# Softmax scale folded into the q evacuation; the negated row maximum goes straight to the exponential

## The diff under test

The scale is multiplied into q when the projection is copied out of PSUM: as the scale operand of ScalarE's activation for the even units, as the first operation of VectorE's `tensor_scalar` for the odd ones (an added second operation where there is a bias, a `tensor_scalar` in place of `tensor_copy` where there is none). The biases of q in attention 1 are scaled when they are copied, in one more small activation. Keys and values go through the same instructions with 1.0. The scores then come out scaled, the exponential has no scale operand, and the negated maximum is its bias without a second instruction; the `max_raw` semaphore and its wait go.

```diff
             def copy_bias(at):
...
-                act.activation(bias_now[:, 0:6], kv_raw[:, 1024:1030], ACT.Copy).then_inc(bias_copied, 1)
+                act.activation(bias_now[:, 0:G], kv_raw[:, 1024:1024 + G], ACT.Copy, scale=L1.scale)
+                act.activation(bias_now[:, G:G + 2], kv_raw[:, 1024 + G:1030], ACT.Copy).then_inc(bias_copied, 2)
...
                 if L.bias:
-                    act.activation(dst, work[0:L.hd, bank, :], ACT.Identity, bias=bias_now[:, col:col + 1])\
-                        .then_inc(S.act_evac, 1)
+                    act.activation(dst, work[0:L.hd, bank, :], ACT.Identity, bias=bias_now[:, col:col + 1],
+                                   scale=scale).then_inc(S.act_evac, 1)
                 else:
-                    act.activation(dst, work[0:L.hd, bank, :], ACT.Copy).then_inc(S.act_evac, 1)
+                    act.activation(dst, work[0:L.hd, bank, :], ACT.Copy, scale=scale).then_inc(S.act_evac, 1)
...
-                                               bias=neg_max[:, i % 2, g:g + 1], scale=L.scale,
+                                               bias=neg_max[:, i % 2, g:g + 1],
...
         def _(dve):
...
                 if L.bias:
-                    dve.tensor_scalar(dst, work[0:L.hd, bank, :], bias_now[:, col:col + 1], None, ALU.add)\
+                    dve.tensor_scalar(dst, work[0:L.hd, bank, :], scale, bias_now[:, col:col + 1], ALU.mult, ALU.add)\
                         .then_inc(S.dve_evac, 1)
                 else:
-                    dve.tensor_copy(dst, work[0:L.hd, bank, :]).then_inc(S.dve_evac, 1)
+                    dve.tensor_scalar(dst, work[0:L.hd, bank, :], scale, None, ALU.mult).then_inc(S.dve_evac, 1)
...
-                dve.tensor_reduce(neg_max_raw[:, b % 2, :], s, AX.X, ALU.max, negate=True)\
-                    .then_inc(S.max_raw, 1)
-                dve.wait_ge(S.max_raw, it * NB + (b + 1))
-                dve.tensor_scalar(neg_max[:, b % 2, :], neg_max_raw[:, b % 2, :], L.scale, None, ALU.mult)\
-                    .then_inc(S.max_done, 1)
+                dve.tensor_reduce(neg_max[:, b % 2, :], s, AX.X, ALU.max, negate=True).then_inc(S.max_done, 1)
```

More of the change, by code:

```diff
@@ L129, in __init__ @@
         self.scores_done = sem(f"{prefix}_scores_done")
-        self.max_raw = sem(f"{prefix}_max_raw")
         self.max_done = sem(f"{prefix}_max_done")
@@ L255, in build_program @@
         minus_mean = sb("minus_mean", [P, NB])
-        neg_max_raw = sb("neg_max_raw", [P, 2, G])
         neg_max = sb("neg_max", [P, 2, G])
@@ L837, in copy_bias, with evac_projection @@
                 act.wait_ge(kv_loaded, at * 16 + 16)
-                act.activation(bias_now[:, 0:6], kv_raw[:, 1024:1030], ACT.Copy).then_inc(bias_copied, 1)
-            def evac_projection(L, S, dst, bank, done, col):
+                act.activation(bias_now[:, 0:G], kv_raw[:, 1024:1024 + G], ACT.Copy, scale=L1.scale)
+                act.activation(bias_now[:, G:G + 2], kv_raw[:, 1024 + G:1030], ACT.Copy).then_inc(bias_copied, 2)
+            def evac_projection(L, S, dst, bank, done, col, scale):
                 act.wait_ge(S.proj_done, done)
                 if L.bias:
-                    act.activation(dst, work[0:L.hd, bank, :], ACT.Identity, bias=bias_now[:, col:col + 1])\
-                        .then_inc(S.act_evac, 1)
+                    act.activation(dst, work[0:L.hd, bank, :], ACT.Identity, bias=bias_now[:, col:col + 1],
+                                   scale=scale).then_inc(S.act_evac, 1)
                 else:
-                    act.activation(dst, work[0:L.hd, bank, :], ACT.Copy).then_inc(S.act_evac, 1)
+                    act.activation(dst, work[0:L.hd, bank, :], ACT.Copy, scale=scale).then_inc(S.act_evac, 1)
             def evacuate(L, S, it, *uses):
@@ L858, in evacuate @@
                             dst = qT[0:L.hd, g, half * HALF:(half + 1) * HALF]
-                        evac_projection(L, S, dst, L.bank[kind, u], L.projected(it, kind, u), G if kind == "kv" else g)
+                        evac_projection(L, S, dst, L.bank[kind, u], L.projected(it, kind, u),
+                                        G if kind == "kv" else g, 1.0 if kind == "kv" else L.scale)
             def evac_v(L, S, it, g):
@@ L1215, in evacuate @@
                             dst = qT[0:L.hd, g, half * HALF:(half + 1) * HALF]
-                        evac_projection(L, S, dst, L.bank[kind, u], L.projected(it, kind, u), G + 1 if kind == "kv" else g)
+                        evac_projection(L, S, dst, L.bank[kind, u], L.projected(it, kind, u),
+                                        G + 1 if kind == "kv" else g, 1.0 if kind == "kv" else L.scale)
             def evac_v(L, S, it, g):
```

## What the kernel has to compute

```python
# attention 0: head size 96, 4 key/value heads with 4 query heads each, two key sources
scores = jnp.einsum('bkgqd,bksd->bkgqs', q, k) * scale      # scale = 1/sqrt(96)
attn = jax.nn.softmax(scores.astype(jnp.float32), axis=-1)
...
# attention 1: head size 128, 8 key/value heads with 4 query heads each, one key source, biases bq, bkv
# scale = 1/sqrt(128)
```

## Where the time went without the edit

| | |
|---|---|
| median of 3 runs | 1273.1 us (1267.16 to 5874.38) |
| profiled execution, its span | 1270.4 us |
| PE busy | 1179.2 us (93%) |
| DVE, ACT, POOL busy | 646.5, 506.6, 369.8 us |
| chain that ended last, by engine | PE 73%, DVE 15%, ACT 6%, issue 4%, POOL 2% |
| in it, by line | DVE neg_max L1289 5%, DVE neg_max_raw L1286 3%, ACT prob L919 3% |
| L1289, the scaling of the maximum (128x4) | 96 times, 93.7 us busy, mean 976 ns, median 356 ns, 170 to 4601 ns |
| L1286, the maximum itself | 96 times, 83.3 us busy, mean 868 ns |
| L919, the exponential | 384 times, 149.3 us busy, 402 ns each |

### Its profile

The page is one execution under the profiler, slowest core; times in us unless marked ns, Lnnn a source line. Parts: engine busy times, 40 slices in busy tenths (PEclk is TensorE's granted clock), DMA queues, the critical chain, the costliest instruction groups (busy, mean ns, idle before and its releaser), DMA issues.

```text
span 1270.4 us, 15419 instructions
## 1 busy us (share of the span) xinstructions
PE 1179.2 (93%) x5582; PEld 926.3 (73%) x5582; DVE 646.5 (51%) x1107; ACT 506.6 (40%) x1369; POOL 369.8 (29%) x249
## 2 busy tenths in 40 slices
PE   5989998998998999987898998989989899898998
PEld 3766776776776678865777887878878788787774
DVE  5364356357248733377634625446254462544764
ACT  4354265246147523423533515335153351533530
POOL 3142043024024174455412404224042240322340
PEclk9999999999999999998999998999999999999997
DMA  7010010000000121100110101001010010100001
GB/s 242 1 38 25 1 37 25 0 25 25 0 18 1 47 91 61 51 34 1 50 34 33 50 0 50 33 33 50 0 50 33 33 50 0 36 33 1 4 8 67
DMA packets 10325, 43.43 MB, mean 34 GB/s; under 512 B 1300, under 2 KB 1556, under 8 KB 7604
## 3 DMA queue, kind: packets, MB, share of 16 engines
q1 hardware_dynamic: 10292, 42.99, 9.7%
HBM read 40.89 MB, written 2.10 MB: 34 GB/s over the span
## 4 chain that ended last, share of the span: by engine, by line
PE 73%; DVE 15%; ACT 6%; issue 4%; POOL 2%; DMA 0%; DVEq 0%; ACTq 0%; POOLq 0%
PE work L435 13%; PE work L436 13%; PE work L437 13%; PE work L496 5%; DVE neg_max L1289 5%; PE yb L435 4%; PE yb L437 3%; PE yb L436 3%; DVE neg_max_raw L1286 3%; ACT prob L919 3%; PE ov L435 3%; PE ov L437 2%; PE pt L435 2%; PE ov L436 2%; PE pt L437 2%
## 5 line engine op out<-in xcount | busy, mean ns | idle before, releaser
L1089 POOL TENSOR_TENSOR prob<-prob,exp_rcp 128x512 f32<-128x512 f32 (+1 forms) x96 | 127.2, 1325 | 698.3 <-DVE exp_rcp L1263 698.3
L919 ACT ACTIVATE prob<-work,neg_max 128x128 f32<-128x128 f32 (+1 forms) x384 | 149.3, 402 | 149.3 <-DVE neg_max L1289 149.1
L435 PE MATMUL work<-xT_hi,q_hi 128*128 128x512 f32 (+1 forms) x448 | 186.7, 417 | 4.8 <-DVE xT_lo L1352 4.8
L436 PE MATMUL work<-xT_lo,q_hi 128*128 128x512 f32 (+1 forms) x448 | 181.4, 405 | 0.0
L437 PE MATMUL work<-xT_hi,q_lo 128*128 128x512 f32 (+1 forms) x448 | 180.9, 404 | 0.0
L496 PE MATMUL work<-kT,qT 128*128 128x128 f32 (+1 forms) x768 | 128.1, 309 | 1.1 <-DVE qT L1201 0.9
L496 PEld LDWEIGHTS work<-kT,qT 128*128 128x128 f32 (+1 forms) x768 | 114.0, 190 | 13.9 <-issue 1.7
L871 ACT ACTIVATE pT_hi<-pt 128x512 fp32r<-128x512 f32 x128 | 73.5, 600 | 117.6 <-PE pt L506 117.4
L1320 DVE TENSOR_TENSOR oT_lo<-ov,oT_hi 32x128 fp32r<-32x128 f32 (+2 forms) x160 | 67.1, 420 | 89.1 <-ACT oT_hi L877 87.8
L435 PE MATMUL yb<-o_hi,oT_hi 128*128 128x512 f32 x224 | 94.2, 421 | 14.8 <-DVE oT_lo L1320 14.8
L435 PEld LDWEIGHTS work<-xT_hi,q_hi 128*128 128x128 f32 (+1 forms) x448 | 84.5, 189 | 28.0 <-DVE xT_lo L1352 5.5
(11 more groups left out here) (182 smaller groups left out, 2196.0 us busy)
## 6 DMA issues: line engine op xcount, KB each, us to landing
q_raw<-in_l_q SPq DMA_DIRECT2D x8, 1024.0 KB, 4.8
o_raw<-in_l_o SPq DMA_DIRECT2D x8, 1024.0 KB, 4.8
kv_raw<-in_l_kv SPq DMA_DIRECT2D x8, 515.0 KB, 3.3
q_raw<-in_l_q SPq DMA_DIRECT2D x4, 768.0 KB, 4.4
o_raw<-in_l_o SPq DMA_DIRECT2D x4, 768.0 KB, 4.2
qT<-in_ctxT SPq DMA_DIRECT2D x4, 512.0 KB, 6.9
x<-in_x SPq DMA_DIRECT2D x2, 1024.0 KB, 12.2
q_raw<-in_up SPq DMA_DIRECT2D x2, 1024.0 KB, 6.2
```

The source lines that it names most:

```text
L435: pe.matmul(dst, l_hi, r_hi, start=first and k == 0, stop=False)
L436: pe.matmul(dst, l_hi, r_lo, start=False, stop=False)
L919: e = act.activation(prob[:, i % 2, g * L.keys:(g + 1) * L.keys], s[:, g, :], ACT.Exp, bias=neg_max[:, i % 2, g:g + 1], scale=L.scale, acc ...
L1089: pool.tensor_tensor(p, p, exp_rcp[:, b % 2, :].unsqueeze(2).broadcast_to([P, G, L.keys]), ALU.mult)\
```

## A guess before measuring

The prediction took TensorE to bound the kernel, stopped by VectorE where the change acts. It summed 53 us of waits and 5 us of clock to 58 us, leaving 1215 us, range 1196 to 1240.

## Timing with the edit

New time over old: 0.9545, so faster.

The changed kernel takes 1206.9 us (1206.82 to 1207.15), against 1273.7 us before. The ratio, estimated from the fast runs alone, is 0.9545, 95% interval 0.95 to 0.959; the quotient of the two medians, of which that of before takes in one stray run of 5874 us, is 0.948. The medians differ by 66.8 us, the spans of the two profiled executions by 65.4 us.

The account below looks back on a forecast made before the run.

Parts of the forecast that it names:

- How the hold reached TensorE: Attention: scaling of the maximum lasts as long as GpSimd's instruction, delaying exponential and low part; TensorE stands from 929.76 to 933.47.
- The stops: TensorE's waits behind the low parts, 58.6 us in all: 53 us of them should go.
- the eight stops of 3.7 us: TensorE's long wait in eight heads, about 30 of the 41.4 us: should vanish whole.
- four fifths of the 28.6 us of shorter waits for VectorE: TensorE's shorter waits behind the low parts: taken to go by four fifths, 0.8 * 28.6 us.
- The clock: TensorE's lower clock after long stops, mean 0.98 over 452 us of attention 1, some 9 us: 5 given back.
- GpSimd's queue taking over: Rival: GpSimd's own queue releases the low parts, all but 10 to 15 us of waits return, 1260 us; within 2%: 0.07.
- The scaled copies out of PSUM: Rival: the new scaled copy waits for GpSimd as the old scaling did, 1260 us; within 2%: 0.07.
- the added work, priced at nothing: One small activation per head and an operation added to copies out of PSUM reading the same elements: no cost.

## Review

### Why the prediction was right, and where its sum was off

**The main cause.** The kernel became faster, from 1273.7 to 1206.9 us, because a VectorE instruction that was held by GpSimd left the path to the low parts that TensorE waits for (`pT_lo` of the transposed probabilities, `oT_lo` of the attention's output: what the high part leaves over of each number, multiplied separately). The multiplication of the maximum, 128x4 numbers from SBUF to SBUF, took 0.17 us alone, but beside a GpSimd instruction it lasted until that one's end, up to 4.60 us; 57 of the 96 multiplications ended 24 to 31 ns behind the end of one. With the multiplication put back behind the maximum and all the rest of the change kept, the kernel took 1269.3 us, as before (ratio 0.9983, 0.9952 to 1.0015); with a reciprocal of the same 128x4 numbers in its place, with the same wait and semaphore, it took 1204.2 us, and each reciprocal took 177 to 180 ns, beside a running GpSimd instruction too. It is not the second instruction that cost the time, but that this one is held.

The Trainium skill, "SBUF — State Buffer", section "Who interferes with whom", says that VectorE's `tensor_scalar` can, when its operands meet the mode's conditions, enter a mode that takes the pair of SBUF ports it shares with GpSimd, that whichever comes first keeps the pair for its whole instruction, and that the other blocks fully. The trace agrees: for each of the 57 held multiplications the GpSimd instruction that it ended with had started first, in the eight longest cases by only 6 to 8 ns. That a port is what they share, no run here shows.

**How the hold reached TensorE: right.** The prediction had VectorE and ScalarE late by the hold, and TensorE standing for 3.71 us in each head of attention 1; the maximum itself it took as not held, and in attention 1 it takes 680 to 694 ns in all 64 places. Starting GpSimd's 4.6 us instruction after the multiplication, in the kernel before, took these stops away and brought 1226.7 us by itself. With the hold kept but the exponential released ahead of it, the kernel took 1235.3 us: both ways, the late exponential and VectorE's order, carry a good part.

**The stops, predicted to give 53 us, gave 45.8.** The sum took the eight stops of 3.7 us whole, 30 us, and four fifths of the 28.6 us of shorter waits for VectorE. The waits for `pT_lo` ahead of the product with the values went as forecast and further, 41.4 to 1.4 us. But four fifths of all the shorter waits, 23 us, was too much; some 16 us went. Those for `oT_lo` ahead of the output projection fell only from 14.8 to 10.4 us, of which 10.0 are in attention 0. Nine of the sixteen there are 0.39 us before and after, and have a chain of their own without the multiplication in it, as the timeline after shows:

```profile
198.63 1.32 ACT L877 ACTIVATE oT_hi<-ov 96x384 fp32r<-96x384 f32 x4 [0.69 <-PE ov L435]
199.98 1.46 DVE L1317 TENSOR_TENSOR oT_lo<-ov,oT_hi 96x384 fp32r<-96x384 f32 x4 [1.83 <-ACT oT_hi L877]
...
201.58 0.47 PE L433 MATMUL yb<-o_hi,oT_hi 128*128 128x512 f32 x1 [0.39 <-DVE oT_lo L1317]
```

ScalarE's high part and VectorE's low part, four instructions each, follow one another, 1.32 and 1.46 us, and TensorE waits 0.39 us for the second. VectorE had been idle for 1.83 us and was not late. The same place of before has the same 0.39 us. The step that failed was to take all waits for VectorE as the multiplication's work without following each to what released it.

**The clock, predicted to give back 5 us, gave most of 19.7.** TensorE's busy time fell by 19.7 us for the same 5582 matmuls. The prediction read some 9 us out of a mean granted clock of 0.98 over 452 us of attention 1, and took about half of it. Both steps were too small. Those 452 us hold only five of the eight long stops; the whole of attention 1 shows more. Before (its length, busy PE, PEld, DVE, ACT, POOL, then PEclk, DMA):

```profile
600.00:1205.00 605.00, 570.16 (x2798) 469.07 (x2797) 291.27 (x442) 238.66 (x723) 158.71 (x99) 0.97 0.09 30
```

And after:

```profile
586.00:1139.00 553.00, 550.76 (x2793) 458.12 (x2792) 223.01 (x379) 237.72 (x730) 158.30 (x99) 1.00 0.09 33
```

The missing 0.03 of 605 us is some 18 us, and after the change nothing is missing. The timeline of before shows what lies behind a long stop:

```profile
934.06 0.63 PE L436 MATMUL ov<-pT_lo,v_hi 128*128 128x512 f32 x1
934.49 0.63 PE L437 MATMUL ov<-pT_hi,v_lo 128*128 128x512 f32 x1
...
936.62 0.40 PE L436 MATMUL work<-xT_lo,q_hi 128*128 128x512 f32 x1
936.86 0.39 PE L437 MATMUL work<-xT_hi,q_lo 128*128 128x512 f32 x1
```

After the 3.71 us stop matmuls start 0.43 us apart, at the lower of the two levels, 1.2 in place of 2.4 GHz; at 936.62 they are back at 0.23 or 0.24. Of the 128x512 matmuls on 128 rows and 128 columns 104 lasted over 0.52 us before and 23 after (71 and none in attention 1), and 81 times 0.2 us is 16 us, most of the 19.7. The whole of what the clock cost behind these stops was to be had, since a head without the stop runs at 1.00. The two errors, 7 us too much and 15 too little, partly cancel; that 1215 us came so near to 1206.9 is in part luck.

**The rivals that did not come.** GpSimd's queue taking over as what releases the low parts would have left about 1260 us; its 4.60 us instruction still runs at the same place, and TensorE is busy for 550.8 of 553 us of attention 1. The scaled copies out of PSUM were not held either: in attention 0, where the plain copy of q became a multiplication, it takes 0.69 us at both times. Nor did the added work, priced at nothing, show: the small activation takes 0.22 us once a head. Whether the rest of the change brings something once the hold is gone, no run shows; in attention 1, which took 557.7 us with the eight long holds avoided and 552.4 after the change, at most about 5 us are left for it.

### What to carry to other kernels

A small instruction that takes many times its own least duration, as here 4.60 against 0.17 us, may be held from outside while it counts as busy: lay its end beside the ends of the other engines' instructions, and if they agree, ask which of the two can be moved, changed in kind, or folded away. Here a reciprocal would have cost nothing where a multiplication cost 65 us, and one wait on GpSimd brought two thirds of the gain without touching the arithmetic. Price a stop of TensorE with the slow matmuls behind it, read from the steps between their starts, and follow each group of waits to its own releaser before it goes into the sum.

### What the runs showed of the hardware

- Two VectorE instructions of the same size from SBUF to SBUF behave differently beside the same GpSimd subtraction of 128x2048: the `tensor_scalar` took 4.60 us, the reciprocal 0.18.
- With the multiplication at 977.10 and GpSimd started behind it, at 977.43, they took 0.17 and 4.63 us; with both at 925.78, GpSimd 6 ns ahead, the multiplication lasted for all of GpSimd's 4.58 us.
- In attention 1 a stop of 3.71 us was followed by matmuls 0.43 us apart, and a stop of 2.02 us by matmuls 0.23 us apart in six heads, and in the other two by some 0.43 us apart, where the mean granted clock of the head was 0.98 in place of 1.00.
